# A LoRA adapter and an int8-corrected linear layer: the last eight x blocks transposed by DMA, V's row groups re-spaced, t split on GpSimd, and batch 0's loads moved ahead of G's stores

## The chip, the cores and the metric

The kernel runs on 1 core of one Trainium2 chip. The metric is the device time of one execution in microseconds (us), here given as the median of three runs and their extremes. Lower is better.

## The reference

`x` is (8, 512, 2048) f32: 8 batches of 512 tokens, so 32 blocks of 128 tokens. Two residual layers follow each other:

```
B_req, A_req = B[adapter_ids], A[adapter_ids]            # rank 16, one adapter per batch
x = x + einsum(bnr,bor->bno, einsum(bni,bri->bnr, x, B_req), A_req)
dW = einsum(i,ijk->jk, scale * wscale, wq) + dot(scale, wzp)      # wq: (8, 2048, 2048) int32
db = einsum(i,ij->j, scale * bscale, bq) + dot(scale, bzp)
x = x + einsum(bsi,oi->bso, x, weight + dW) + bias + db
```

## The kernel before

**What is computed.** The kernel builds V = identity + weight + dW once, transposes it onto the partitions, and writes both layers as one product: out = x V^T + t G, where t = x B^T has 16 columns and G = A^T V^T is a stack of 16 rows per batch. x and V are each kept as two f16 parts ("high" and "low"), so that one 512-column tile of one block is 16 x 3 = 48 f16 matmuls of 128x512 (`product_step`, L1389) and one more for the stack (`stack_product`, L1394). V has 16 row groups of 128 output rows. Groups 0 to 7 give the first half of the output columns, groups 8 to 15 the second half.

**The stages.** (1) Up to about 394 us: groups 0 to 7 of V are built, and the first 8 blocks get the first half of their columns. (2) The main stage, 394 to 987 us, which the change touches: the other 24 blocks (`MAIN`, numbered j = 0 to 23) get their first half of columns, two tiles each, and groups 8 to 15 of V are built alongside. (3) G's second half (two products at L1306). (4) `batch_again`: the four blocks of batch 0 get their second half, eight tiles from 1025 to 1111 us. (5) The other 28 blocks get their second half in pairs with Strassen's seven products. Stage 3 and the start of stage 4 are touched too.

**The main stage's order.** It is cut into 48 slots (`SLOTS`), one tile each, two per block. `main_steps[slot]` holds steps with a place `at` from 0 to 16, the position among the 16 product steps. All engines walk the same lists, in order, and take their own part of each step. The steps are:

- `x_abs`, `x_pow2`, `x_scaled`: absolute sums of the next block's x (ScalarE, L668), a power of two as scale (VectorE, L964 and `pow2`), and x scaled in place (ScalarE, L712).
- `x_turn`, four per block at 0, 3, 6, 9 of the odd slot: TensorE transposes four 128x128 f32 tiles into a PSUM bank (`group`, L1288), ScalarE copies the f16 high part out (L675), VectorE writes the low part (L960). `x_landed` makes TensorE wait for the fourth before the block's t product. After the fourth, ScalarE issues the load of the block after (`load_x`, L657).
- `t_parts`: after the t product (L1315, L1316) VectorE splits t into three bf16 parts (L1014 to L1027); `tt` at 8.5: TensorE transposes them (L1322), ScalarE copies them (L719) and stores the block's x parts and t (`keep`, L723, L725) for stages 4 and 5.
- `terms`, 16 per row group: VectorE adds one 128x1024 piece of one adapter's int32 wq (L980); SyncE loads the pieces into four buffers as they come free (L407). Then `v_abs`, `v_pow2`, `v_scaled` and four `v_turn` (TensorE transposes v_nat) in the group's turn slot. v_nat is a single buffer: SyncE loads the next group's weight (L415) only after the fourth `v_turn`.
- An evacuation of the tile before at each slot's start: ScalarE (L733), GpSimd multiplies by V's inverse scales (L531) and issues the store (L533).

```
BY_DMA = ()
ROW_SLOTS = SLOTS // ROWS
ROW_TURN, ROW_SCALE = 4, 3
X_TURN_AT, V_TURN_AT = (0, 3, 6, 9), (2, 5, 10, 13)
```

So the turn slots of the eight groups are 4, 10, 16, 22, 28, 34, 40, 46. A path for blocks in `BY_DMA` is written but unused: `x_high` (ScalarE writes the scaled f16 high part tile by tile), `x_low` (VectorE writes the low part), and then SyncE would issue two DMA transposes of 128x2048 f16 and the next load of x.

**SyncE after the main stage.** It loads A's parts (L445), stores G's second half in 12 transfers (`store_g`, L387), waits for them, and only then loads batch 0's blocks back (L457, L458). GpSimd waits for each half's six stores and loads the stack (L618, L620).

## Time and profile before

| | |
|---|---|
| median of 3 runs | 1650.21 us (1646.96 to 1651.51) |
| the profiled execution: its own time | 1651.43 us |
| its span, first to last instruction | 1649.7 us |
| TensorE busy | 1492.6 us (90%), granted clock 0.962 on average |
| VectorE, ScalarE, GpSimd busy | 966.1, 529.0, 371.1 us |
| HBM read, written | 226.05 MB, 73.18 MB |

The profiled execution took 1.2 us more than the median. 1.7 us of its time lie outside the span. A busy TensorE is not TensorE at its peak, since matmuls overlap and their ends are modelled: the pace is read from the starts of successive rows.

### The profile page before, as it was taken

To read this page: it belongs to the slowest core of one execution; us is meant where nothing else is said; L and a number is where in the kernel's file an instruction comes from. 1 tells how busy PE (TensorE), PEld (TensorE's weight loads), DVE (VectorE), ACT (ScalarE), POOL (GpSimd) and SP (SyncE) were. 2 spreads that over 40 slices of the span, in tenths; PEclk is the share of its full clock that TensorE was granted. 3 is DMA by queue.
4 is the path that set the end of the run, shared out by engine and by line. 5 is a ranking of instruction groups with operands and counts; after the bars stand their busy time and mean duration, and the time that the engine had idled before them with its cause. 6 is when DMAs were issued, how large, how long until landed. Compare 5 with 4: busy or idle time off the path is not lost.

```text
span 1649.7 us, 22735 instructions
## 1 busy us (share of the span) xinstructions
PE 1492.6 (90%) x8946; PEld 845.5 (51%) x8946; DVE 966.1 (59%) x1578; ACT 529.0 (32%) x832; POOL 371.1 (22%) x539
## 2 busy tenths in 40 slices
PE   0347898899999999999999995999999999999996
PEld 0336787777555555555555552444444444444442
DVE  2797676813554646454554637758566566666650
ACT  1464422223435343434435321212222222222220
POOL 2034353542111111111112110112212121222211
PEclk9757999999999999999999997999999999999998
DMA  8887788874676768585676723122222222232210
GB/s 253 285 321 279 274 299 312 285 294 162 220 258 230 253 214 280 193 281 213 227 264 224 257 90 107 58 106 87 97 80 83 91 83 79 87 98 97 93 64 25
DMA packets 91434, 301.12 MB, mean 183 GB/s; under 512 B 19657, under 2 KB 23195, under 8 KB 80192
## 3 DMA queue, kind: packets, MB, share of 16 engines
q1 hardware_dynamic: 60272, 188.00, 34.2%
q10 hardware_dynamic: 14768, 70.13, 11.4%
q0 software_dynamic: 16288, 41.55, 7.1%
q8 instruction: 70, 1.15, 0.3%
q14 instruction: 36, 0.29, 0.1%
HBM read 226.05 MB, written 73.18 MB: 181 GB/s over the span
## 4 chain that ended last, share of the span: by engine, by line
PE 78%; DMA 8%; DVE 5%; ACT 3%; issue 3%; POOL 1%; DVEq 1%; POOLq 0%; SPq 0%; ACTq 0%
PE acc L1389 32%; PE tr L1454 18%; PE acc L1454 13%; PE acc L1373 5%; PE tr L1288 5%; DMA wq_sb<-in_wq 5%; ACT xf L668 2%; PE g_ps L1306 1%; DVE v_nat L980 1%; PE misc L1315 1%; DMA half<-in_lora_a 1%; PE tr L1460 1%; DVE half L980 1%; DMA g_st<-xf 1%; PE acc L1394 1%
## 5 line engine op out<-in xcount | busy, mean ns | idle before, releaser
L1389 PE MATMUL acc<-vt,xt 128*128 128x512 f16 x2304 | 524.2, 379 | 0.0
L1389 PEld LDWEIGHTS acc<-vt,xt 128*128 128x128 f16 x2304 | 222.3, 98 | 233.5
L980 DVE SCALAR_TENSOR_TENSOR v_nat<-wq_sb,coef,v_nat 128x1024 f32<-128x1024 int32 x192 | 239.7, 1282 | 14.7 <-DMA wq_sb<-in_wq 14.4
L531 POOL TENSOR_TENSOR out_sb<-out_sb,v_inv 128x512 f32<-128x512 f32 (+1 forms) x88 | 89.3, 1015 | 646.8 <-ACT out_sb L733 646.7
L960 DVE TENSOR_TENSOR xt<-tr,xt 128x512 f16<-128x512 f32 x104 | 70.9, 689 | 171.4 <-ACT xt L675 171.4
L632 POOL TENSOR_TENSOR xt<-xt,v_inv 128x512 f32<-128x512 f32 x56 | 70.7, 1262 | 396.2 <-ACT xt L903 395.6
L1454 PE MATMUL tr<-vt,wq_sb 128*128 128x512 f16 x672 | 149.6, 379 | 0.8 <-issue 0.8
L1454 PE MATMUL acc<-half,wq_sb 128*128 128x512 f16 x672 | 149.6, 379 | 0.0
L1373 PE MATMUL acc<-vt,half 128*128 128x256 f16 x1152 | 132.8, 277 | 1.3 <-ACT out_sb L733 1.3
L1373 PEld LDWEIGHTS acc<-vt,half 128*128 128x128 f16 x1152 | 113.8, 99 | 17.3 <-ACT out_sb L733 2.3
L733 ACT ACTIVATE out_sb<-acc,x_sc 128x512 f32<-128x512 f32 (+1 forms) x80 | 47.9, 599 | 206.6 <-PE acc L1394 124.0
L1454 PEld LDWEIGHTS tr<-vt,wq_sb 128*128 128x128 f16 x672 | 65.5, 98 | 80.6 <-issue 1.3
L1454 PEld LDWEIGHTS acc<-half,wq_sb 128*128 128x128 f16 x672 | 65.7, 98 | 79.4
L1389 PE MATMUL acc<-half,xt 128*128 128x512 f16 x384 | 85.7, 384 | 16.4 <-DMA t_t<-t_stack 16.4
L980 DVE SCALAR_TENSOR_TENSOR half<-wq_sb,coef,half 128x1024 f32<-128x1024 int32 x64 | 83.6, 1331 | 25.8 <-DMA wq_sb<-in_wq 25.7
L675 ACT ACTIVATE xt<-tr 128x512 f16<-128x512 f32 x104 | 60.5, 593 | 98.9 <-PE tr L1288 98.9
L1288 PE MATMUL tr<-ident,x_nat 128*128 128x128 f32 x464 | 71.8, 287 | 18.4 <-ACT x_nat L712 18.4
L1288 PEld LDWEIGHTS tr<-ident,x_nat 128*128 128x128 f32 x464 | 70.4, 194 | 32.3 <-ACT x_nat L712 18.7
L1238 DVE TENSOR_TENSOR xf<-xf 128x512 f32<-128x512 f32 x56 | 83.9, 1537 | 0.0
L712 ACT ACTIVATE x_nat<-x_nat,x_sc 128x2048 f32<-128x2048 f32 x29 | 58.0, 2001 | 58.2 <-DVE x_sc L956 58.2
L1454 PE MATMUL tr<-vt,x_nat 128*128 128x512 f16 x336 | 74.8, 379 | 0.0
L1454 PE MATMUL acc<-vt,x_nat 128*128 128x512 f16 x336 | 74.8, 379 | 0.0
(193 smaller groups left out, 1825.4 us busy)
## 6 DMA issues: line engine op xcount, KB each, us to landing
wq_sb<-in_wq SPq DMA_DIRECT2D x256, 512.0 KB, 5.9
x_nat<-in_x ACTq DMA_DIRECT2D x29, 1024.0 KB, 6.6
xt_parts<-xt ACTq DMA_DIRECT2D x26, 1024.0 KB
wq_sb<-xt_parts SPq DMA_DIRECT2D x42, 512.0 KB, 4.2
out<-out_sb POOLq DMA_DIRECT2D x56, 256.0 KB, 3.2
out<-xt POOLq DMA_DIRECT2D x56, 256.0 KB, 3.1
v_nat<-in_weight SPq DMA_DIRECT2D x12, 1024.0 KB, 6.0
v_nat<-xt_parts SPq DMA_DIRECT2D x14, 512.0 KB, 4.0
```

The source lines that it names most:

```text
L531: pool.tensor_tensor(own, own, v_inv[:, cols], ALU.mult).then_inc(out_ready, 1)
L632: pool.tensor_tensor(own, own, v_inv[:, cols], ALU.mult).then_inc(pair_mult, 1)
L675: act.activation(dst, group_view(tr[bank]), ACT.Copy).then_inc(hi_done, 1)
L712: act.activation(place, place, ACT.Copy, scale=x_sc[:, scale_slot, 0:1]).then_inc(x_scaled, 1)
L733: act.activation(out_sb[:, parity, 0:size], acc[parity][:, 0:size], ACT.Copy, scale=inv).then_inc(acc_free, 1)
L960: dve.tensor_tensor(dst, group_view(tr[bank]), part_hi, ALU.subtract).then_inc(tr_free, 1)
L980: dve.scalar_tensor_tensor(dst, wq_sb[:, n % WQ_SLOTS, :], coef[:, 0, a:a + 1], dst, ALU.mult, ALU.add).then_inc(wq_used, 1)
L1238: dve.tensor_tensor(f_tile(2 + j), f_tile(2 + j), f_tile(j), ALU.subtract).then_inc(prep_step, 1)
L1288: last = pe.transpose(tr[bank][:, i * P:(i + 1) * P], by_tile[:, m * GROUP + i, :], ident[:])
L1373: pe.matmul(bank, xt_first[q][:, px, k, :], vt0[:, pv, k, step * GP:(step + 1) * GP], start=(k == 0 and s == 0), stop=False)
L1389: pe.matmul(bank[:], xt[:, slot, px, k, :], vt[half][:, pv, k, col:col + TILE], start=(k == 0 and s == 0), stop=False)
L1454: last = pe.matmul(bank[:], x_part[:, px, k, :], v_part(pv, k), start=(start and k == 0 and s == 0), stop=False, skip_group_check=True)
```

## The change

1. `BY_DMA` is now blocks 16 to 23. Their 32 `x_turn` steps are gone. ScalarE, not SyncE, issues their two DMA transposes and the load of the next block (`x_send`), at 11 of the block's last-but-one slot (for block 16 at 2 of slot 31).
2. `ROW_TURN` is now (4, 8, 14, 18, 24, 28, 36, 44), and the 16 terms of a group are spread evenly between the turn slots: 2.27 slots where turns are four slots apart, 4.27 for six, 6.27 for eight.
3. t of the main blocks is copied out of PSUM by ScalarE (`t_copy`) and split by six GpSimd instructions, as in stage 1, in place of seven on VectorE.
4. SyncE loads batch 0's first two blocks back before it stores G.

```diff
-        BY_DMA = ()
-        ROW_SLOTS = SLOTS // ROWS
-        ROW_TURN, ROW_SCALE = 4, 3
+        BY_DMA = tuple(range(16, MAIN))
+        ROW_TURN = (4, 8, 14, 18, 24, 28, 36, 44)
...
-                return [(late, 0.1, "x_abs"), (late, 6.5, "x_pow2"), (late, 7, "x_scaled")]
+                return [(late, 0.3, "x_abs"), (late, 6.5, "x_pow2"), (late, 7, "x_scaled")]
             if early(j):
-                return [(late - 1, 11.5, "x_abs"), (late, 0.5, "x_pow2"), (late, 1, "x_high"), (late, 5, "x_low")]
-            return [(late, 0.1, "x_abs"), (late, 6.5, "x_pow2"), (late, 7, "x_high"), (late, 11, "x_low")]
+                return [(late - 1, 11.5, "x_abs"), (late, 0.5, "x_pow2"), (late, 1, "x_high"), (late, 5, "x_low"), (late, 11, "x_send")]
+            return [(late, 0.3, "x_abs"), (late, 6.5, "x_pow2"), (late, 7, "x_high"), (late, 11, "x_low"), (late + 1, 2, "x_send")]
...
-            for slot, at, n in ROW_TERMS:
-                main_steps[row_slot(i, slot)].append((at if slot >= 0 or i else n, "terms", (ROWS + i, n)))
-            at_scale, at_turn = main_steps[row_slot(i, ROW_SCALE)], main_steps[row_slot(i, ROW_TURN)]
+            first, end = (ROW_TURN[i - 1] + 0.95 if i else 0.1), ROW_TURN[i] - 0.78
+            for n in range(PIECES):
+                at = first + (end - first) * n / PIECES
+                main_steps[int(at)].append((at % 1 * KB, "terms", (ROWS + i, n)))
+            at_scale, at_turn = main_steps[ROW_TURN[i] - 1], main_steps[ROW_TURN[i]]
...
+            for slot in range(2):
+                sp.wait_ge(kept[slot], 32 * KEPT_EACH)
+
+            def load_back(j):
+                sp.wait_ge(tile_done, P4_N0 + (j - 1) * COLS + 1)
+                sp.dma_start(xt[:, j % 2].rearrange("p s k c -> p (s k c)"), xt_dram[j]).then_inc(back_in[j % 2], 16)
+                sp.dma_start(t_t[:, j % 2, :], tt_dram[j]).then_inc(back_in[j % 2], 16)
+
+            for j in range(2):
+                load_back(j)
             for c in range(HALF // TILE):
                 store_g(sp, STEPS + c, slice(HALF + c * TILE, HALF + (c + 1) * TILE),
                         half_parts(c), g_out[c])
             for c in range(HALF // TILE):
                 sp.wait_ge(g_out[c], 16 * G_STORES)
...
+            for j in range(2, PER_BATCH):
+                load_back(j)
...
+                t_parts(FIRST + j, j % PER_BATCH)
                 for c in range(COLS):
...
+            def x_send(j):
+                act.wait_ge(x_lo_ok, sum(n <= j for n in BY_DMA))
+                act.wait_ge(tile_done, MAIN_N0 + 2 * (j - 2) + 3)
+                act.wait_ge(kept[j % 2], 32 * (1 + j // 2))
+                for part, own in enumerate((x_high, x_low[:])):
+                    act.dma_start_transpose(out=xt[:, j % 2, part], in_=own).then_inc(xt_in[j % 2], 16)
+                if j + 1 < MAIN:
+                    load_x(FIRST + j + 1)
```

ScalarE in the pair of slots of one late block. Before (x_nat is x as loaded, xt the transposed parts, tr a PSUM bank, xt_parts the store of the parts):

```order
L733 ACTIVATE out_sb<-acc,x_sc 128x512 [waits out_free1,tile_done]
L668 ACTIVATE xf,sums<-x_nat 128x1024 [waits x_in]
L668 ACTIVATE xf,sums<-x_nat 128x1024
L712 ACTIVATE x_nat<-x_nat,x_sc 128x2048 [waits x_scale]
L719 ACTIVATE t_t<-misc 99x128 [waits tt_done,kept0]
L723 DMA xt_parts<-xt 128x4096 [waits tt_ok]
L725 DMA t_stack<-t_t 99x128
L733 ACTIVATE out_sb<-acc,x_sc 128x512 [waits out_free0,tile_done]
L675 ACTIVATE xt<-tr 128x512 [waits tr_done,kept1]
```

Now, with the same two evacuations (L733):

```order
L733 ACTIVATE out_sb<-acc1,x_sc 128x512 [waits out_free1,tile_done]
L715 ACTIVATE t_both<-misc 128x32 [waits t_done,t_steps]
L825 ACTIVATE xf<-x_nat,x_sc 128x2048 [waits xt_in0,x_scale]
L719 ACTIVATE t_t<-misc 99x128 [waits tt_done,kept0]
L723 DMA xt_parts<-xt 128x4096 [waits tt_ok]
L725 DMA t_stack<-t_t 99x128
L833 DMA_TRANSPOSE xt<-xf 128x16x128 [waits kept1,tile_done,x_lo_ok]
L833 DMA_TRANSPOSE xt<-x_low 128x16x128
L651 DMA x_nat<-in_x 128x2048
L733 ACTIVATE out_sb<-acc0,x_sc 128x512 [waits out_free0,tile_done]
L662 ACTIVATE xf,sums<-x_nat 128x1024 [waits x_in]
L662 ACTIVATE xf,sums<-x_nat 128x1024
```

The store of the parts, the two transposes and the next load now stand in a row on ScalarE, and the sums of the next x stand a slot earlier, ahead of the next evacuation.

GpSimd at the first slot of the main stage, before (g_st is the stack of G's rows for a batch, v_inv V's inverse scales):

```order
L598 DMA g_st<-g_stack 96x512 [waits tile_done,gb_out,g_first_out]
L599 DMA g_st<-bias_stack 3x512
L598 DMA g_st<-g_stack 96x512
L599 DMA g_st<-bias_stack 3x512
L531 TENSOR_TENSOR out_sb<-out_sb,v_inv 128x512 [waits acc_free]
L533 DMA out_0<-out_sb 128x512 [waits out_ready]
```

Now:

```order
L591 DMA g_st<-g_stack 96x512 [waits tile_done,gb_out,g_first_out]
L592 DMA g_st<-bias_stack 3x512
L591 DMA g_st<-g_stack 96x512
L592 DMA g_st<-bias_stack 3x512
L534 TENSOR_TENSOR t_f<-t_both 128x16 [waits tt_done,t_copied]
L536 CAST t_st<-x_sc 128x3 [waits x_scale]
L538 CAST t_st<-t_f 128x48 [waits t_steps]
L540 TENSOR_TENSOR t_rest<-t_f,t_st 128x16 [waits t_steps]
L542 CAST t_st<-t_rest 128x32 [waits t_steps]
L544 TENSOR_TENSOR t_st<-t_rest,t_st 128x16 [waits t_steps]
L524 TENSOR_TENSOR out_sb<-out_sb,v_inv 128x512 [waits acc_free]
```

The split of t stands behind the evacuation of the tile before and, at each batch's first block, behind four loads. 

SyncE between the main stage and batch 0, before:

```order
L445 DMA wq_sb<-a_parts 128x4096 [waits wq_used]
L387 DMA g_stack<-wq_sb 8x16x512 [waits g_ok]
L387 DMA g_stack<-wq_sb 8x16x512 x5
L387 DMA g_stack<-wq_sb 8x16x512 [waits g_ok]
L387 DMA g_stack<-wq_sb 8x16x512 x5
L457 DMA xt<-xt_parts 128x4096 [waits kept1,kept0,tile_done,g_out1,g_out0]
L458 DMA t_t<-t_stack 99x128
```

Now:

```order
L433 DMA wq_sb<-a_parts 128x4096 [waits wq_used]
L440 DMA xt<-xt_parts 128x4096 [waits tile_done,kept1,kept0]
L441 DMA t_t<-t_stack 99x128
L440 DMA xt<-xt_parts 128x4096 [waits tile_done]
L441 DMA t_t<-t_stack 99x128
L383 DMA g_stack<-wq_sb 8x16x512 [waits g_ok]
L383 DMA g_stack<-wq_sb 8x16x512 x5
```

The first two blocks' loads no longer wait for G's stores (g_ok and g_out are set by them). The third block's load does.

## Rows read from the trace of the kernel before

**Rows 1.** One window of the main stage, all engines

```profile
core 0: us, PE busy (x) PEld busy (x) DVE busy (x) ACT busy (x) POOL busy (x), PEclk, DMA share, GB/s
543.00:617.00 74.00, 73.63 (x461) 40.02 (x459) 38.98 (x84) 31.28 (x47) 13.03 (x17) 1.00 0.70 239
```

**Rows 2.** Timeline of TensorE, first two slots: start, us, engine, line

```profile
394.69 0.18 PE L1315 MATMUL misc<-bt,xt 128*128 128x32 f16 x1
...
406.14 0.60 PE L1288 MATMUL tr<-ident,x_nat 128*128 128x128 f32 x4
406.58 2.10 PE L1389 MATMUL acc<-vt,xt 128*128 128x512 f16 x9
...
418.49 0.18 PE L1315 MATMUL misc<-bt,xt 128*128 128x32 f16 x1
```

**Rows 3.** Timeline of TensorE behind the main stage

```profile
998.52 10.52 PE L1306 MATMUL g_ps<-half,wq_sb 128*128 128x512 f16 x48 [1.07 <-DVE v_nat L1033]
1025.41 12.04 PE L1389 MATMUL acc<-half,xt 128*128 128x512 f16 x48 [16.38 <-DMA t_t<-t_stack]
```

**Rows 4.** Timeline of SyncE and of GpSimd there

```profile
1000.95 16.37 SPq L387 DMA_DIRECT2D g_stack<-wq_sb  x12
1020.13 0.32 SPq L457 DMA_DIRECT2D xt<-xt_parts  x1
...
1007.95 0.54 POOL L620 DMA_DIRECT2D g_st<-g_stack  x1 [17.11 <-DMA g_stack<-wq_sb]
```

**Rows 5.** Waits in the main stage: who for whom, us, times, longest

```profile
PE misc L1315 <- DVE xt L960: 2.6, 6, 0.7
```

**Rows 6.** Transfers of one tile: us to landing min/median/max (x_nat, then v_nat); chain

```profile
DMA to landing us min/median/max: 4.8/6.3/7.9
...
DMA to landing us min/median/max: 5.9/6.0/7.0
...
22.11 14.14 DMA half<-in_lora_a
```

**Rows 7.** Groups by form: sums and scaling of x, term, on ScalarE and VectorE

```profile
L980 DVE SCALAR_TENSOR_TENSOR v_nat<-wq_sb,coef,v_nat 128x1024 f32<-128x1024 int32 x30 | 37.4, 1278 | 0.0
L668 ACT ACTIVATE xf<-x_nat 128x1024 bf16<-128x1024 f32 x10 | 10.6, 1057 | 3.0 <-DMA x_nat<-in_x 2.4
L712 ACT ACTIVATE x_nat<-x_nat,x_sc 128x2048 f32<-128x2048 f32 x5 | 10.0, 2002 | 12.0 <-DVE x_sc L956 12.0
```

**Rows 8.** Timelines at the first turn slot (VectorE, TensorE); weight loads on SyncE

```profile
435.51 0.29 DVE L985 TENSOR_TENSOR v_nat<-v_nat,ident 128x128 f32<-128x128 f32 x1
...
443.13 0.19 PE L1315 MATMUL misc<-bt,xt 128*128 128x32 f16 x1 [0.68 <-DVE xt L960]
...
L415 SPq DMA_DIRECT2D v_nat<-in_weight x7: 327/328/328, 454.4 to 899.7; - x7
```

**Rows 9.** Windows of 5 us, all engines, columns as in rows 1

```profile
405.00:410.00 5.00, 5.00 (x29) 2.90 (x27) 2.08 (x3) 1.77 (x3) 1.76 (x2) 1.00 0.99 370
```

**Rows 10.** Chain that ended last: product starts of two blocks' first slots

```profile
568.46 5.20 PE acc L1389 x24
...
693.00 5.20 PE acc L1389 x24
```

**Rows 11.** Timeline of GpSimd in those two slots and in stage 1

```profile
569.92 0.58 POOL L533 DMA_DIRECT2D out<-out_sb  x1 [0.30 <-POOL out_sb L531]
...
696.62 0.52 POOL L599 DMA_DIRECT2D g_st<-bias_stack  x1
...
107.46 0.22 POOL L541 TENSOR_TENSOR t_f<-t_both 128x16 f32<-128x16 f32 x1 [8.46 <-ACT t_both L802]
...
110.74 1.12 POOL L551 TENSOR_TENSOR t_st<-t_rest,t_st 128x16 bf16<-128x16 f32 x1
...
126.28 0.22 POOL L541 TENSOR_TENSOR t_f<-t_both 128x16 f32<-128x16 f32 x1 [1.44 <-ACT t_both L802]
...
127.45 0.22 POOL L551 TENSOR_TENSOR t_st<-t_rest,t_st 128x16 bf16<-128x16 f32 x1
```

More of the change, by code:

```diff
@@ L435, in _ @@
                         load_weight(i[0] + 1, v_nat[:], main_group[kind, i] + 1)
-                    elif kind == "x_low":
-                        sp.wait_ge(x_lo_ok, sum(n <= i for n in BY_DMA))
-                        sp.wait_ge(tile_done, MAIN_N0 + 2 * (i - 2) + 3)
-                        sp.wait_ge(kept[i % 2], 32 * (1 + i // 2))
-                        for part, own in enumerate((x_high, x_low[:])):
-                            sp.dma_start_transpose(out=xt[:, i % 2, part], in_=own).then_inc(xt_in[i % 2], 16)
-                        if i + 1 < MAIN:
-                            sp.dma_start(x_nat[:], x_v[FIRST + i + 1]).then_inc(x_in, 16)
             sp.wait_ge(wq_used, 2 * ROWS * PIECES)
@@ L451, in _ @@
                 sp.wait_ge(g_out[c], 16 * G_STORES)
-            for slot in range(2):
-                sp.wait_ge(kept[slot], 32 * KEPT_EACH)
-            for j in range(PER_BATCH):
-                sp.wait_ge(tile_done, P4_N0 + (j - 1) * COLS + 1)
-                sp.dma_start(xt[:, j % 2].rearrange("p s k c -> p (s k c)"), xt_dram[j]).then_inc(back_in[j % 2], 16)
-                sp.dma_start(t_t[:, j % 2, :], tt_dram[j]).then_inc(back_in[j % 2], 16)
+            for j in range(2, PER_BATCH):
+                load_back(j)
             def part(blk, first):
@@ L533, in store_tile, with t_parts @@
                 pool.dma_start(dst, own).then_inc(out_free[parity], 16)
-            def t_parts(q):
+            def t_parts(q, x_scale_slot):
                 thrice = t_f[:].rearrange("p (u r) -> p u r", u=1).to_broadcast([P, 3, RANK])
@@ L542, in t_parts @@
                 pool.wait_ge(x_scale, q + 1)
-                pool.tensor_copy(t_st[:, 6 * RANK:STACK], x_sc[:, q, 0:1].to_broadcast([P, 3]))
+                pool.tensor_copy(t_st[:, 6 * RANK:STACK], x_sc[:, x_scale_slot, 0:1].to_broadcast([P, 3]))
                 pool.wait_ge(t_steps, T_POOL * q + 1)
@@ L570, in _ @@
                 if kind == "t_parts":
-                    t_parts(i)
+                    t_parts(i, i)
                 elif kind == "v_parts":
@@ L715, in x_hi, with t_copy @@
                 hi(g, bank, dst[:, 0, m * GROUP:(m + 1) * GROUP, :])
+            def t_copy(q):
+                if q:
+                    act.wait_ge(t_steps, T_POOL * (q - 1) + 1)
+                act.wait_ge(t_done, q + 1)
+                act.activation(t_both[:], t_ps, ACT.Copy).then_inc(t_copied, 1)
             def tt_copy(q, slot):
@@ L798, in _ @@
                 elif kind == "t_copy":
-                    if i:
-                        act.wait_ge(t_steps, T_POOL * (i - 1) + 1)
-                    act.wait_ge(t_done, i + 1)
-                    act.activation(t_both[:], t_ps, ACT.Copy).then_inc(t_copied, 1)
+                    t_copy(i)
                 elif kind == "tt":
@@ L843, in main @@
                             x_to_high(i)
+                        elif kind == "x_send":
+                            x_send(i)
+                        elif kind == "t_parts":
+                            t_copy(FIRST + i)
                         elif kind == "tt":
@@ L1010, in v_lo @@
                 lo(g, bank, vt[half][:, 1, ks, bass.ds(o, P)], vt[half][:, 0, ks, bass.ds(o, P)])
-            def t_parts(q, slot):
-                dve.wait_ge(t_done, q + 1)
-                dve.tensor_copy(t_lo[:], t_ps[:, 0:RANK])
-                dve.drain()
-                dve.tensor_tensor(t_f[:], t_ps[:, RANK:2 * RANK], t_lo[:], ALU.add)
-                dve.drain()
-                thrice = t_f[:].rearrange("p (u r) -> p u r", u=1).to_broadcast([P, 3, RANK])
-                twice = t_rest[:].rearrange("p (u r) -> p u r", u=1).to_broadcast([P, 2, RANK])
-                dve.tensor_copy(t_st[:, 0:3 * RANK].rearrange("p (u r) -> p u r", u=3), thrice)
-                dve.tensor_copy(t_st[:, 6 * RANK:STACK], x_sc[:, slot, 0:1].to_broadcast([P, 3]))
-                dve.drain()
-                dve.tensor_tensor(t_rest[:], t_f[:], t_st[:, 0:RANK], ALU.subtract)
-                dve.drain()
-                dve.tensor_copy(t_st[:, 3 * RANK:5 * RANK].rearrange("p (u r) -> p u r", u=2), twice)
-                dve.drain()
-                dve.tensor_tensor(t_st[:, 5 * RANK:6 * RANK], t_rest[:], t_st[:, 3 * RANK:4 * RANK],
-                                  ALU.subtract).then_inc(t_split, 1)
             def g_parts(n, bank, whole, rest, parts):
@@ L1135, in main @@
                         if kind == "t_parts":
-                            t_parts(FIRST + i, i % PER_BATCH)
                             dve.tensor_copy(x_inv[:, FIRST + i:FIRST + i + 1], x_sc[:, i % PER_BATCH, 1:2])
```

4 lines of the change are left out of this document (removed).

## Prediction

> **What bounds the kernel now.** I read the windows of the main stage first. TensorE is busy for 73.6 of 74.0 us at full granted clock, while VectorE and ScalarE are busy for 39 and 31 us, and the DMA engines for 0.70 of the time [rows 1]. So only what TensorE issues, or waits for, sets this stage's end. Its timeline shows no gaps between rows: a block's first slot runs from 394.69 to 406.14 (11.45 us) and its second to 418.49 (12.35 us) [rows 2], so a block takes 23.8 us. Behind the main stage the same timeline has one large hole: batch 0's first tile waits 16.38 us for its t from DRAM and then runs its 48 matmuls in 12.04 us, where the 48 of the product before took 10.52 [rows 3]. The waits list gives TensorE only 2.6 us on the low parts of x in the whole stage [rows 5]. The change touches these two places.
>
> **The loads ahead of G's stores.** SyncE issues the 12 stores of G from 1000.95 to 1017.3, waits for them, and issues batch 0's first load at 1020.13 [rows 4]. Without that wait the first block's load needs only that its buffer is free, which is so one tile before the main stage ends, and the second's only the stage's end at 987. Both land, at the 6.3 us of a 1 MB load of x [rows 6], before the second product of G ends at about 1009. What is late next is the stack: the first tile's last matmul needs G from DRAM. Its load is issued at 1007.95 already now [rows 4], and the matmul stands 10.4 us behind 1009, so nothing waits. The stores move back by four issues of about 0.3 us [rows 4], which happen while SyncE waits for G anyway. The third block's load now stands behind the stores, but is allowed only after two tiles. The hole goes whole, **-16.4 us**, and the tile after it runs at the pace of the others, 12.04 - 10.4 = **-1.6 us**. The bounds are -18 and, if half of it returned, -9.
>
> **The transposes leave TensorE.** A group of four starts at 406.14 and the product after it at 406.58 [rows 2], so it costs 0.44 us. Eight blocks of four groups are 32: **-14.1 us**. TensorE also waits at some blocks for the fourth low part; a third of 2.6 us [rows 5] is **-1 us**, as far as no new wait takes its place.
>
> **What takes their place.** The chain of one late block is: its x lands, two sums (2 x 1.06 and the reading of the results, some 2.5 us), the power of two (five tiny instructions, some 1.2 us), the high part (2.0 us as the scaling of the same size), the low part (twice a term's size, 2.5 us), all from [rows 7], then two transposes and the next load. A pair of slots without transposes is 23.8 - 4 x 0.44 = 22.0 us. From the pair's start: evacuation and t copy 1.2 (an estimate), high part 3.2, low part by 6 or 7 (it can stand behind one term), the store of the block's parts, then the transposes at 7.1. x must have landed, and its 2.5 us of sums be over, by the next pair's first evacuation at 22.2, because the sums stand ahead of it on ScalarE: that leaves 12.6 us for the transposes and the load together. For the pair of transposes, 2 x 0.5 MB, the trace has no row. Its nearest is the 1 MB load, 6.3 us, and with that as price and 6.3 us more for the load the sum is 12.6: it just fits. Above lies the gather of A's 1 MB in small pieces, 14.14 us [rows 6]; below, nothing excludes that load and transposes overlap, so 3 us. I take 6.3, since both move whole rows, and with it **+4 us**: the store of 1 MB stands right ahead of them, two V groups still load alongside, and block 16 enters this chain without a head start. Bounds: 0 and +50 (the rival below).
>
> The Trainium skill (DMA: Bandwidth & Descriptors, Latency and other measured facts) has a DMA transpose at an effective 261 GB/s in one kernel; an estimate from it is 4 us for the pair, and by it this term would be 0. No row here can show it yet.
>
> **V's denser groups.** Three groups (turns at 8, 18, 28) now have four slots between turns, 13.7 + 12.35 + 11.45 + 12.35 = 49.9 us, where the first of them, the turn slot, is 11.45 + 4 x 0.44 and some 0.5 for V's scales. Inside, the weight load is issued 454.4 - 443.1 = 11.3 us into the turn slot and lands 6.0 us later [rows 6, 8], at 17.3. The last sum (435.8) came 7.3 us before 443.13, and TensorE still waited 0.68 [rows 8]; so it must come by 49.9 - 6.6 = 43.3. Sixteen terms are 20.5 us on VectorE [rows 7], and five low parts and a power of two add some 4.5 (estimates: a low part, with half a term's columns, 0.65; five tiny instructions 1.2): it fits in 26 us. The DMA engines must carry 12 pieces of wq (6.3 MB), an x load, a store of parts (1.05 MB each) and two output tiles (0.5 MB) in the same 26 us, 8.9 MB. The best 5 us shown moved at 370 GB/s with the engines busy for 0.99 [rows 9]: 24 us. The 239 GB/s at a busy share of 0.70 in rows 1 come to 341 at full share and to 307 at a share of 0.9: 26 and 29 us. So between 0 and 3.3 us per group; I take 1.7: **+5 us**. Bounds: 0 and +15. Groups six or eight slots apart had room before and have it now.
>
> **t's split on GpSimd.** VectorE loses seven instructions per block; it was not the bound, so this is 0. On GpSimd the split stands behind the evacuation of the tile before, whose store is issued until 570.50 when the product began at 568.46 [rows 10, 11]: 2.0 us in. TensorE wants the result 5.2 us in (the 24 matmuls of rows 10). In stage 1 the six instructions took from 1.4 us (126.28 to 127.67) to 4.4 us (107.46 to 111.86) [rows 11]. So 3.1 us are free: mostly nothing, 1.3 us at the worst. At a batch's first block four more loads are issued ahead, until 697.14 where the product began at 693.00 [rows 10, 11]: 4.1 us in, so TensorE waits 0.3 to 3.3 us, six times. Where the slot holds V's turns, the split is wanted about 0.9 later. I take 1 us at each of the six: **+6 us**. Bounds: 0 and +25.
>
> The rule that speaks against this move is in the Trainium skill (SBUF — State Buffer, SBUF: two separate sides): a VectorE instruction with two SBUF inputs and a GpSimd one that reads SBUF lock each other out for a whole instruction. The trace agrees: the same small instruction took 0.22 us once and 1.12 us another time [rows 11].
>
> **The sum.** 1651.4 - 18.0 - 14.1 - 1 + 4 + 5 + 6 = 1633.3 us, against the profiled execution's own time, which is 1.2 above the median of the runs: **1632 us**. About 0.3%, 5 us, is what a measurement of this kernel can tell from no change.
>
> **The rivals.**
>
> *Everything is covered (17%).* The pair of transposes lands within 6 us, V's sums within 43. Then only the gains count: 1617 us. For it: each bound above starts at 0. Against: three separate places must all fit with 0 to 3 us to spare.
>
> *The DMA engines become the bound (11%).* The dense groups get 307 GB/s or less and are 4 to 5 us late each, and the two late groups are pushed by the transposes: +11 on the forecast, 1643 us. For it: 0.99 busy in a window already at less load [rows 9]. Against: 0.70 over a whole cycle [rows 1].
>
> *GpSimd's split is late at most blocks (9%).* With terms no longer held up by t on VectorE, they run on into the time of the split, and two or three of six instructions wait for a term of 1.28 us: 4.4 us, as at 107.46, in 16 slots without V turns, 1.3 us each: +16, 1648 us. This is what the lock rule of the Trainium skill (SBUF — State Buffer) would give if it struck at most blocks.
>
> *The transposes are slow (11%), the case that ends slower.* All else equal, a block's chain is 2.5 + 1.2 + 2.0 + 2.5 + 6.3 = 14.5 us plus the pair T; above T = 7.5, each us adds one us to each of the last seven blocks, as x_send, the load and the sums follow each other in one queue and the evacuation waits behind the sums. At T = 14.1 that is 7 x 6.6 = 46 us more: 1678 us. It is slower than before from T = 10.6 on. For it: the trace has no row of a transpose; ScalarE issues it too, and if its issue takes microseconds, not the 0.32 of a plain one [rows 4], the same holds. In a sentence of its own: the Trainium skill (DMA: Bandwidth & Descriptors, Queues, rings and completion order) has descriptors of one queue start in order, so the load stands behind the pair.
>
> That the change does less than it says I leave at 2%, at about 1650: TensorE's order has 8 x 16 transposes fewer, but G's stack could prove late.
>
> **How the numbers follow.** The forecast, with one or two of the three small costs, has 50% (1622 to 1642). Faster by over 0.3% (below 1645) are forecast, full cover, most of the DMA-bound case and a little of GpSimd's: 0.50 + 0.17 + 0.09 + 0.04 = 0.80. Slower (above 1655) is the slow transpose, 0.11 with a little of GpSimd's dropped. The rest, 0.09, is the same. The range 1616 to 1649 leaves out the slow transposes and the tails.
>
> **What would show it.** Right: no wait over 1 us at the first tile of batch 0, whose start follows the second G product; no transposes of x after slot 29; a transpose pair landing within 8 us of its issue; TensorE's waits on the transposed t at the batches' first blocks only; VectorE's last term of a dense group about 6.6 us before the turn slot. Wrong: TensorE waiting at the t product of blocks 17 to 23 for a DMA; terms waiting for wq over 2 us a group; an idle ScalarE ahead of the sums of x with the evacuation behind them late.

## The result and the profile after

| | before | changed |
|---|---|---|
| median | 1650.86 us (1646.96 to 1652.46, 4 runs) | 1686.95 us (1680.12 to 1694.01, 4 runs) |
| span of the profiled execution | 1649.7 us | 1692.3 us |

The change makes the kernel slower: ratio 1.0223, 95% interval 1.0176 to 1.0269. The forecast was 1632 us. The time is 38 us above the upper end of the range and beyond the rival with slow transposes (1678). One of its two gains came in full, the other was swallowed. The profiled execution of the changed kernel is the slowest of its four, so its rows add up to 42.6 us more than before, where the medians differ by 36.1.

**The loads ahead of G's stores did what was forecast.** The timeline of TensorE, filtered to the stack products (the last matmul of each tile) and to rows with a wait, at the end of the main stage:

```profile
1047.37 0.38 PE L1385 MATMUL acc<-g_st,t_t 99*128 99x512 bf16 x1
1059.19 10.52 PE L1297 MATMUL g_ps<-half,wq_sb 128*128 128x512 f16 x48 [1.07 <-DVE v_nat L1025]
```

The 16.38 us wait that stood behind this row before [rows 3] is gone: 32.53 us pass from this last stack product of the main stage to batch 0's first (50.57 before), 18.0 less.

**The main stage became 60.3 us longer** (592.1 us from the stack product just ahead of its first tile to that of its last tile before, 652.4 now): 26.8 us in its first 31 tiles and 33.5 behind them, where 32 groups of transposes are gone. Most of the second part is two tiles: the first tile of block 16 takes 36.84 us, where an undisturbed one takes 11.45, and that of block 20 takes 28.75, where an undisturbed tile with V's turns takes 13.7. The first tiles of blocks 18 and 22 lose 4.4 and 3.4 us; those of blocks 17, 19, 21 and 23 at most 0.5. The waits list for TensorE in this stage (total us, times, longest):

```profile
PE misc L1313 <- POOL t_st L544: 22.7, 8, 9.6
PE misc L1306 <- issue: 12.2, 1, 12.2
PE misc L1306 <- DMA bt<-b_parts: 8.5, 1, 8.5
PE acc L1385 <- ACT t_t L719: 8.2, 3, 3.9
```

The first is the split of t on GpSimd. "issue" is the wait for block 16's transposes, and the third stands at block 20, as the next rows show. Before, TensorE waited 2.6 us for low parts of x in the whole stage [rows 5], and for none of these. ScalarE around block 16, from its timeline (in brackets the idle time before and what ended it):

```profile
805.00 0.69 ACT L733 ACTIVATE out_sb<-acc,x_sc 128x512 f32<-128x512 f32 x1 [2.81 <-PE acc L1385]
805.77 2.79 ACTq L833 DMA_TRANSPOSE xt<-xf  x1
808.59 5.69 ACTq L833 DMA_TRANSPOSE xt<-x_low  x1
814.31 0.60 ACTq L651 DMA_DIRECT2D x_nat<-in_x  x1
830.27 1.06 ACT L662 ACTIVATE xf<-x_nat 128x1024 bf16<-128x1024 f32 x1 [24.59 <-DMA x_nat<-in_x]
...
833.79 3.80 ACT L825 ACTIVATE xf<-x_nat,x_sc 128x2048 f16<-128x2048 f32 x1 [0.49 <-DVE x_sc L966]
845.42 0.28 ACT L719 ACTIVATE t_t<-misc 99x128 bf16<-99x128 bf16 x1 [7.83 <-PE misc L1313]
```

Three things can be read here. The two issues hold ScalarE for 8.5 us, not for the 0.32 of a plain one. The load of the next x behind them takes 16.0 us from issue to its first reader, where it took 6.3 [rows 6]; over all late blocks its median is 5.5, so this is a matter of block 16. And the high part takes 3.80 us, the taken price being 2.0. TensorE's side, with GpSimd's of the same block under it:

```profile
827.73 0.19 PE L1306 MATMUL misc<-bt,xt 128*128 128x32 f16 x1 [12.19 <-issue]
...
844.98 0.34 PE L1313 MATMUL misc<-ident_b,t_st 128*99 128x128 bf16 x1 [9.63 <-POOL t_st L544]
```

```profile
836.88 0.52 POOL L592 DMA_DIRECT2D g_st<-bias_stack  x1
837.42 0.23 POOL L534 TENSOR_TENSOR t_f<-t_both 128x16 f32<-128x16 f32 x1
837.59 0.19 POOL L536 CAST t_st<-x_sc 128x3 bf16<-128x3 f32 x1
837.72 3.59 POOL L538 CAST t_st<-t_f 128x48 bf16<-128x48 f32 x1
841.38 1.15 POOL L540 TENSOR_TENSOR t_rest<-t_f,t_st 128x16 f32<-128x16 f32 x1
842.60 1.12 POOL L542 CAST t_st<-t_rest 128x32 bf16<-128x32 f32 x1
843.80 1.12 POOL L544 TENSOR_TENSOR t_st<-t_rest,t_st 128x16 bf16<-128x16 f32 x1
```

and VectorE's low part of the next x:

```profile
837.62 3.64 DVE L1120 SCALAR_TENSOR_TENSOR x_low<-x_nat,x_sc,xf 128x2048 f16<-128x2048 f32 x1 [2.09 <-ACT xf L825]
```

The pair of transposes was there 22.0 us after its first issue (805.77 to 827.73). Then the evacuation, which stood on ScalarE behind the sums of the late x, held GpSimd's store, its four loads and t's split back. The split took 7.5 us where it took 1.4 to 4.4 [rows 11]: one cast of it lasted 3.59 us, and ended within 0.1 us of VectorE's low part, which ran beside it. The windows of the same stretch:

```profile
core 0: us, PE busy (x) PEld busy (x) DVE busy (x) ACT busy (x) POOL busy (x), PEclk, DMA share, GB/s
...
820.00:825.00 5.00, 0.00 (x0) 0.00 (x0) 0.00 (x0) 0.00 (x0) 0.00 (x0) 0.50 1.28 116
```

In these 5 us no engine computes, the DMA engines are busy throughout (the view prints a share above 1), and they move 116 GB/s, against 370 at a share of 0.99 before [rows 9].

The eight pairs of transposes landed 21.8, 12.8, 10.8, 8.5, 16.0, 12.1, 10.3 and 6.8 us after their first issue, blocks 16 to 23. At block 20 TensorE stood still from 936.5. The pair was there at 940.8, but something else came later. The two issues (2.88 and 8.95 us, from 924.80) and the next load's had held ScalarE, and with it an evacuation, until 937.40. GpSimd's multiplication waited for that, its load of B's part (bt) stands behind the multiplication, and TensorE waited for B's part. GpSimd's rows and TensorE's:

```profile
938.16 1.15 POOL L524 TENSOR_TENSOR out_sb<-out_sb,v_inv 128x512 f32<-128x512 f32 x1 [17.92 <-ACT out_sb L733]
...
940.19 0.54 POOL L503 DMA_DIRECT2D bt<-b_parts  x1
```

```profile
945.03 0.21 PE L1306 MATMUL misc<-bt,xt 128*128 128x32 f16 x1 [8.50 <-DMA bt<-b_parts]
```

### The profile page after: what moved, and what is told of

It reads as the page before. It is cut to its first block, busy times and chain, and to the rows that moved or that the text cites. A ratio compares the mean times of both kernels' runs of the same rounds, so it can differ in the third digit from the quotient of the medians.

```text
span 1692.3 us, 22366 instructions
## 1 busy us (share of the span) xinstructions
PE 1494.6 (88%) x8818; PEld 831.7 (49%) x8818; DVE 945.9 (56%) x1386; ACT 529.1 (31%) x824; POOL 422.8 (25%) x683
## 4 chain that ended last, share of the span: by engine, by line
PE 63%; DMA 14%; DVE 7%; ACT 4%; issue 3%; ACTq 3%; POOL 3%; DVEq 1%; POOLq 0%; SPq 0%
PE acc L1380 21%; PE tr L1445 17%; PE acc L1445 13%; DMA wq_sb<-in_wq 8%; PE acc L1364 5%; PE tr L1279 3%; ACTq L833 3%; DMA x_nat<-in_x 3%; PE g_ps L1297 2%; DVE v_nat L990 2%; ACT xf L662 1%; DMA v_nat<-in_weight 1%; ACT xf L825 1%; DVE x_low L1120 1%; DVE half L990 1%
## 5 line engine op out<-in xcount | busy, mean ns | idle before, releaser
L1380 PE MATMUL acc<-vt,xt 128*128 128x512 f16 x2304 | 535.1, 386 | 0.0
L1380 PEld LDWEIGHTS acc<-vt,xt 128*128 128x128 f16 x2304 | 226.1, 100 | 249.5 <-issue 16.6
L990 DVE SCALAR_TENSOR_TENSOR v_nat<-wq_sb,coef,v_nat 128x1024 f32<-128x1024 int32 x192 | 246.5, 1314 | 69.7 <-DMA wq_sb<-in_wq 40.9
L524 POOL TENSOR_TENSOR out_sb<-out_sb,v_inv 128x512 f32<-128x512 f32 (+1 forms) x88 | 94.5, 1074 | 628.9 <-ACT out_sb L733 628.8
L733 ACT ACTIVATE out_sb<-acc,x_sc 128x512 f32<-128x512 f32 (+1 forms) x80 | 47.9, 599 | 238.3 <-PE acc L1385 108.0
L974 DVE TENSOR_TENSOR tot<-sums 128x1 f32<-128x1 f32 x32 | 5.0, 157 | 146.9 <-ACT xf L662 146.9
L662 ACT ACTIVATE xf<-x_nat 128x1024 bf16<-128x1024 f32 x58 | 61.3, 1057 | 78.1 <-DMA x_nat<-in_x 67.7
L970 DVE TENSOR_TENSOR half<-tr,half 128x512 f16<-128x512 f32 x56 | 36.4, 686 | 85.6 <-ACT half L669 85.3
L970 DVE TENSOR_TENSOR xt<-tr,xt 128x512 f16<-128x512 f32 x72 | 48.4, 686 | 56.0 <-ACT xt L669 56.0
L1445 PE MATMUL tr<-half,v_nat 128*128 128x512 f16 x336 | 74.8, 379 | 0.0
```

The costliest lines, as they stand in the source:

```text
L524: pool.tensor_tensor(own, own, v_inv[:, cols], ALU.mult).then_inc(out_ready, 1)
L662: s = act.activation(junk, src[:, h * PIECE:(h + 1) * PIECE], ACT.Abs, bias=c0[:] if done is v_abs else 0.0, accum_out=sums[:, col + h:col ...
L733: act.activation(out_sb[:, parity, 0:size], acc[parity][:, 0:size], ACT.Copy, scale=inv).then_inc(acc_free, 1)
L970: dve.tensor_tensor(dst, group_view(tr[bank]), part_hi, ALU.subtract).then_inc(tr_free, 1)
L990: dve.scalar_tensor_tensor(dst, wq_sb[:, n % WQ_SLOTS, :], coef[:, 0, a:a + 1], dst, ALU.mult, ALU.add).then_inc(wq_used, 1)
L1380: pe.matmul(bank[:], xt[:, slot, px, k, :], vt[half][:, pv, k, col:col + TILE], start=(k == 0 and s == 0), stop=False)
```

## The experiments

Each run is set against the kernel before, measured beside it on the same chip: runs 1 to 4, 5 to 8 and 9 to 12 form three groups. Where runs of different groups are compared, differences of the ratios are taken times 1650 us, "by ratio".

**1. The loads alone** (base of the next three):

```diff
+            for j in range(2):
+                load_back(j)
             for c in range(HALF // TILE):
                 store_g(...)
...
-            for j in range(PER_BATCH):
+            for j in range(2, PER_BATCH):
+                load_back(j)
```

> The kernel before with one part of the change: batch 0's first two loads ahead of G's stores. The stretch from the main stage's last stack product to the next stack product fell from 50.57 to 32.53 us when the whole change was made. If that gain is the loads' own, this kernel takes 18 us less than the one before, about 1632.5, with the main stage at 592 us. Rival: the gain hung on the main stage ending later or on the lighter VectorE; then less than 10 us is gained. It is the base for the next three, each of which adds one part to it.

Measured: 1631.39 us, ratio 0.9895 (0.9877 to 0.9913), so 17.3 us less by ratio, 18.4 by medians. The stretch between the stack products is 32.53 us here too. The gain is the loads' own. This is also the fastest kernel of the study that computes everything.

**2. Plus V's denser groups** (on run 1, with the change's even spread of terms):

```diff
-        ROW_SLOTS = SLOTS // ROWS
-        ROW_TURN, ROW_SCALE = 4, 3
+        ROW_TURN = (4, 8, 14, 18, 24, 28, 36, 44)
```

> The loads ahead plus V's new turn slots and terms, t still split on VectorE, all x turned on TensorE. Theory V: the excess of the first 30 slots (26.8 us) lies at slots 6 to 8, 16 to 18 and 26 to 28, ahead of and in the three dense turn slots, because the DMA engines and VectorE are full there; then this kernel takes 18 to 25 us more than the loads alone (some 1652), nearly all at these slots. Rival T: the split on GpSimd made the waits there (some were for t_st and t_t); then this kernel takes 0 to 6 us more (the +5 of the prediction, 1637).

Measured: 1647.03 us, 0.9985 (0.9969 to 1.0001): 15.6 more than the loads alone. The tiles in the three dense places are long: 15.4 and 14.1 us ahead of the turn slot 8, and again ahead of 18 and 28. VectorE in one of them:

```profile
465.86 2.55 DVE L987 SCALAR_TENSOR_TENSOR v_nat<-wq_sb,coef,v_nat 128x1024 f32<-128x1024 int32 x2 [2.58 <-DMA wq_sb<-in_wq]
468.33 0.17 DVE L1021 COPY t_lo<-misc 128x16 f32<-128x16 f32 x1
...
469.83 2.56 DVE L987 SCALAR_TENSOR_TENSOR v_nat<-wq_sb,coef,v_nat 128x1024 f32<-128x1024 int32 x2
472.92 1.28 DVE L987 SCALAR_TENSOR_TENSOR v_nat<-wq_sb,coef,v_nat 128x1024 f32<-128x1024 int32 x1 [0.53 <-DMA wq_sb<-in_wq]
474.12 0.15 DVE L971 TENSOR_TENSOR tot<-sums 128x1 f32<-128x1 f32 x1
```

and what TensorE waits for:

```profile
469.91 0.26 PE L1329 MATMUL misc<-ident_b,t_st 128*99 128x128 bf16 x1 [1.48 <-DVE t_st L1034]
477.45 0.39 PE L1401 MATMUL acc<-g_st,t_t 99*128 99x512 bf16 x1 [2.10 <-ACT t_t L718]
```

The terms wait 2.6 us for wq, though the DMA engines are not full over this group (a share of 0.81 and 286 GB/s from 452 to 478 us). t's split stands behind them, so the transpose of t waits; x's power of two (`tot`, L971) stands behind three terms more, ScalarE's scaling of x (2 us) behind that, and its copy of t behind the scaling, so the stack product waits too. V's own deadline, on which the forecast had worked, is hardly missed: the turn slots 8, 18 and 28 take 13.70, 14.47 and 15.01 us, where an undisturbed one takes 13.7.

**3. Plus t's split on GpSimd** (on run 1):

```diff
+                t_parts(FIRST + j, j % PER_BATCH)
                 for c in range(COLS):
```

> The loads ahead plus t's split on GpSimd, V's row groups as before, all x turned on TensorE. Theory V: the split costs a few us at slot 0 and at some first blocks of batches where GpSimd issues four loads, 5 to 8 us in all (1639). Rival T: it is late at most blocks, because VectorE's two-input instructions hold GpSimd's up, and costs 16 us or more (1648).

Measured: 1642.43 us, 0.9954 (0.9934 to 0.9975): 11.0 more than the loads alone. The waits stand at first blocks of batches, 1.53, 3.84, 2.22 and 2.77 us; the longest:

```profile
501.83 0.35 PE L1313 MATMUL misc<-ident_b,t_st 128*99 128x128 bf16 x1 [3.84 <-POOL t_st L544]
510.07 0.38 PE L1385 MATMUL acc<-g_st,t_t 99*128 99x512 bf16 x1
```

```profile
500.00:505.00 5.00, 3.17 (x9) 1.25 (x10) 0.53 (x1) 0.41 (x2) 1.55 (x6) 0.60 0.89 309
505.00:510.00 5.00, 5.00 (x18) 2.00 (x17) 0.00 (x0) 0.00 (x0) 0.00 (x0) 0.71 0.35 139
```

The tile takes 18.45 us instead of 11.45: 3.84 of the 7.0 are the wait, and behind it the granted clock (0.60 and 0.71, third column from the end) is below full.

**4. Plus the DMA transposes** (on run 1):

```diff
+        BY_DMA = tuple(range(16, MAIN))
+            def x_send(j):
...
+                for part, own in enumerate((x_high, x_low[:])):
+                    act.dma_start_transpose(out=xt[:, j % 2, part], in_=own).then_inc(xt_in[j % 2], 16)
+                if j + 1 < MAIN:
+                    load_x(FIRST + j + 1)
```

> The loads ahead plus the last eight blocks transposed by DMA from ScalarE, V's row groups as before, t split on VectorE. Theory A: ScalarE's queue is held some 8.5 us per block by the two issues, the first pair takes some 20 us to land, and the high and low parts cost 3.7 us each; against 14 us gained on TensorE that leaves 15 to 25 us more than the loads alone (some 1652), with single waits of 8 us or more at slots 32 and 40. Rival: the transposes hurt only together with a late split on GpSimd and V's dense groups; alone they gain 5 to 14 us (1618 to 1627).

Measured: 1701.25 us, 1.0323 (1.0292 to 1.0354): 69.9 more than the loads alone, and 16.5 more by ratio than the whole change. That is about three to five times what theory A gave, and the rival had a gain. Single waits of TensorE at t products reach 18.4 us:

```profile
800.14 0.19 PE L1322 MATMUL misc<-bt,xt 128*128 128x32 f16 x1 [14.05 <-issue]
828.28 0.21 PE L1322 MATMUL misc<-bt,xt 128*128 128x32 f16 x1 [4.51 <-DMA xt<-x_low]
894.87 0.21 PE L1322 MATMUL misc<-bt,xt 128*128 128x32 f16 x1 [18.38 <-DMA xt<-x_low]
```

```profile
867.99 2.13 ACTq L832 DMA_TRANSPOSE xt<-xf  x1
870.14 6.72 ACTq L832 DMA_TRANSPOSE xt<-x_low  x1
876.89 0.78 ACTq L650 DMA_DIRECT2D x_nat<-in_x  x1
877.77 0.69 ACT L732 ACTIVATE out_sb<-acc,x_sc 128x512 f32<-128x512 f32 x1 [13.37 <-issue]
898.23 1.06 ACT L661 ACTIVATE xf<-x_nat 128x1024 bf16<-128x1024 f32 x1 [19.77 <-DMA x_nat<-in_x]
```

The pair issued at 867.99 is there at 894.87, 26.9 us later; the x behind it 21.3 us after its own issue, the longest of this run (median 6.4). ScalarE computed nothing for 13.4 us ahead of the evacuation, and 9.7 of these went to the three issues.

**5. Plain copies in place of the transposes** (on run 4):

```diff
-act.dma_start_transpose(out=xt[:, j % 2, part], in_=own)
+act.dma_start(xt[:, j % 2, part].rearrange("p k c -> p (k c)"), own)
```

> The kernel of the fourth run (loads ahead plus DMA transposes, 1701) with the two transposes of each late block replaced by plain DMA copies of the same 0.5 MB each, issued at the same place of ScalarE's queue; x of these blocks stays untransposed, which leaves that part of the computation out. Theory A (the transpose itself is what is dear: 2 to 14 us to issue, 7 to 20 us to land, and the load of the next x behind it in the queue): the issues take about 0.4 us, the copies land in 3 to 6 us, the waits of 14 to 18 us go, and the 14 us gained on TensorE stay: 1617 to 1630. Rival (the longer chain of sums, high and low part and load is what is late): 1670 or more, with waits of over 5 us left at most of the late blocks.

Measured: 1627.51 us, 0.9876 (0.9848 to 0.9903); x of these blocks stays untransposed. With the same bytes from the same place of the same queue 74 us go by ratio: the loss is the transposes'. But only 3 us (by ratio, the intervals overlap) of the 14 gained on TensorE are left over the loads alone. Two waits, 4.8 us for B's part (its load stands on GpSimd behind a late store) and 2.5 for the stack, make their tiles 7.6 and 2.9 us longer than their like; the tile behind the second is 1.5 longer, and the turn slot 46 is 1.8 longer. So even transposes at the pace of plain copies would not have brought the forecast: with V's 14.9 and t's 5.6 us of the runs below, an estimate by adding is 1650.

**6. The load of x ahead of the transposes** (on run 4, the same queue):

```diff
                 act.wait_ge(x_lo_ok, sum(n <= j for n in BY_DMA))
+                if j + 1 < MAIN:
+                    load_x(FIRST + j + 1)
...
                     act.dma_start_transpose(out=xt[:, j % 2, part], in_=own).then_inc(xt_in[j % 2], 16)
-                if j + 1 < MAIN:
-                    load_x(FIRST + j + 1)
```

> The kernel of the fourth run with the load of the next block's x issued ahead of the two transposes, in the same queue. Theory A1 (the load waits behind transposes that are still under way; it landed up to 21 us after its issue): the load lands 6 to 8 us after x_low is written, at the price of a later transpose; 25 to 45 us of the 70 come back, 1655 to 1675. Rival A2 (each block's pair of transposes takes about a block's time by itself, or ScalarE's busy queue is the loss): less than 10 us come back, over 1690.

Measured: 1712.97 us, 1.0389 (1.0368 to 1.0410), slower than run 4 by 11 us by ratio. Theory A1 falls. The load lands in 5.9 us (median), but the issues of the transposes behind it took 21.6 us of ScalarE at block 16 (7.73 and 13.88) and up to 25.8 later.

**7. The transposes issued from SyncE** (on run 4; the load of x stays on ScalarE, right behind the low part):

```diff
-                    act.dma_start_transpose(out=xt[:, j % 2, part], in_=own).then_inc(xt_in[j % 2], 16)
+                    elif kind == "x_send":
...
+                            sp.dma_start_transpose(out=xt[:, i % 2, part], in_=own).then_inc(xt_in[i % 2], 16)
```

> The transposes of the fourth run issued from SyncE, and the load of the next x from ScalarE as soon as the low part is written. Theory A2 (ScalarE's queue, held 5 to 18 us per block by the two issues, delays the evacuation and the sums): the evacuations of the even slots are no longer late and most of the 70 us go, below 1650. Theory A1 (only the load's place counts): within 8 us of the run with the load first. Rival A3 (V's terms wait for wq behind SyncE's slow issues, or the transposes land late wherever they are issued): 1680 or more.

Measured: 1660.82 us, 1.0070 (1.0046 to 1.0093): 42 us of the 70 come back by ratio. Away from ScalarE's queue the transposes cost less than half. How much of the 42 is the freed ScalarE, and how much that SyncE's loads now wait behind the issues and leave the DMA engines to the transposes, this run does not separate. TensorE is released 13.8 and 13.2 us after a first issue:

```profile
794.90 0.19 PE L1324 MATMUL misc<-bt,xt 128*128 128x32 f16 x1 [9.27 <-issue]
821.35 0.19 PE L1324 MATMUL misc<-bt,xt 128*128 128x32 f16 x1 [2.97 <-DMA xt<-x_low]
```

```profile
781.08 8.47 SPq L435 DMA_TRANSPOSE xt<-xf  x1
789.61 3.17 SPq L435 DMA_TRANSPOSE xt<-x_low  x1
...
808.10 6.86 SPq L435 DMA_TRANSPOSE xt<-xf  x1
```

What is left, 29 us over the loads alone, is this landing time and the loads of wq and of the weight, which now stand behind SyncE's 12 us of issues: VectorE waits 48 us for them in these tiles.

**8. GpSimd's four loads behind t's split** (on run 3):

```diff
+                t_parts(FIRST + j, j % PER_BATCH)
                 if j % PER_BATCH == 0:
...
-                t_parts(FIRST + j, j % PER_BATCH)
```

> The kernel of the third run (loads ahead plus t's split on GpSimd, 1642) with the four loads of the stack at a batch's first block issued behind t's split, no longer ahead of it. Theory Q (the 11 us come from GpSimd's 2.1 us of issues ahead of the split, at batches' first blocks alone, and from the clock that falls after each wait): 8 to 11 us come back, 1631 to 1635, no wait over 1 us on t_st. Rival L (GpSimd's instructions locked out by VectorE's terms make the split late): less than 5 us come back.

Measured: 1633.50 us, 0.9911 (0.9885 to 0.9938): 7 us come back by ratio, a little under the 8 expected; the interval touches that of run 3, but the trace is clear: no wait for t_st over 0.25 us is left, where run 3 had 10.4 us of them. One wait of 1.9 us for the stack came in its place, at slot 8. Theory Q holds: what cost time was the order in GpSimd's queue. With V's terms at their old spacing a lock by VectorE delays nothing that TensorE waits for.

**9 and 10. Dense groups with half the bytes, or half the adds** (on run 2):

```diff
+                    w = PIECE // 2 if isinstance(r, int) and r >= ROWS else PIECE
-                    sp.dma_start(wq_sb[:, n % WQ_SLOTS, :],
-                                 wq_v[a, bass.ds(r, 1), :, h * PIECE:(h + 1) * PIECE].rearrange(
+                    sp.dma_start(wq_sb[:, n % WQ_SLOTS, 0:w],
+                                 wq_v[a, bass.ds(r, 1), :, h * PIECE:h * PIECE + w].rearrange(
```

(run 9; run 10 cuts the operands of VectorE's terms with the same `w` and leaves the loads. Both leave half of the sums out.)

> The kernel of the second run (V's denser groups, 1647, 15.6 us over the loads alone) with the loads of wq in the main stage cut to half their columns; VectorE still adds full pieces, half of them old data, so half of the sums are left out of the computation. Theory D (the terms of a dense group are late because wq's transfers and the weight's saturate the DMA engines; x's power of two and t's split, which stand behind the terms in VectorE's queue, are late with them): 10 to 15 us come back, 1632 to 1637, and the waits for t_st and t_t at slots 6 to 8, 16 to 18 and 26 to 28 go. Rival Q (VectorE's own time, 20.5 us of terms in the 26 us window, is what is short): less than 5 us come back.

> The kernel of the second run with each term of the main stage adding only half of its piece's columns (half of the sums are left out), all loads as they were. Theory D: the terms wait for the same loads; less than 5 us come back, 1642 or more. Rival Q: 10 to 15 us come back, 1632 to 1637. If both this run and the one before it give most back, the two compete in one chain and neither alone is the bound.

Measured: 1632.25 us with half the bytes, 0.9908 (0.9889 to 0.9927), 12.7 back by ratio of V's 14.9; 1637.53 us with half the adds, 0.9924 (0.9905 to 0.9943), 10.1 back. The intervals of the two overlap. VectorE's waits for wq between 445 and 770 us, in run 2, run 9 and run 10 (us, times, longest):

```profile
DVE v_nat L987 <- DMA wq_sb<-in_wq: 14.5, 10, 3.7
```

```profile
DVE v_nat L988 <- DMA wq_sb<-in_wq: 3.2, 3, 2.0
```

```profile
DVE v_nat L988 <- DMA wq_sb<-in_wq: 36.5, 26, 4.8
```

Both give most back, as loads and adds are one chain, but the wait for wq goes only with the bytes. With half the adds VectorE merely waits longer for the same loads. Theory D had said that half the adds would give less than 5 back; that part of it missed. So the dense groups are late by loads and adds together, and neither alone is the bound. Whether the loads are held by the DMA engines' pace or by having only four buffers is not shown.

**11. The whole change without t's move** (`t_parts` as before, on VectorE):

> The whole change but for t's split, which stays on VectorE. The parts alone cost 15.6 us (V), 11.0 (t) and 69.9 (transposes) over the loads alone, 96.5 together, while the whole change costs 55.6. Theory R (V's last two groups, spread over eight slots each, halve the transfers of wq beside the transposes and take some 40 us off their price): 1670 to 1685. Rival S (it is the split on GpSimd that helps the transposes, since VectorE's queue is free for the low part): 1700 to 1720.

Measured: 1682.49 us, 1.0189 (1.0161 to 1.0217). Theory R's time holds and S's does not: beside V's dense-first spread the transposes cost 33.7 us by ratio (runs 2 and 11), not 70.6 (runs 1 and 4). That it is the lighter traffic of V's last groups is R's reading, which run 12 supports. t's move adds 5.6 us to it, the difference to the whole change; the intervals of these two overlap.

**12. Run 4 with half the bytes of wq** (the edit of run 9, which leaves half of the sums out):

> The kernel of the fourth run (DMA transposes from ScalarE, V's row groups as before, 1701) with the loads of wq in the main stage cut to half their columns (half of the sums are left out). Theory C (a pair of transposes lands in 16 to 24 us because wq's transfers share the DMA engines with it): the pairs land in 10 to 14 us, and 25 to 45 us come back, 1655 to 1675. Rival O (the transposes' own pace and the issues on ScalarE set it): less than 10 us come back, 1690 or more.

Measured: 1647.78 us, 0.9996 (0.9979 to 1.0013): 54 us of the 70 come back by ratio, more than theory C had asked. The median of the low part's transpose, from its own issue to landing, in run 4 and here:

```profile
xt<-x_low ACTq DMA_TRANSPOSE x8, 14.8
```

```profile
xt<-x_low ACTq DMA_TRANSPOSE x8, 10.1
```

TensorE is released 17.9 us after the first issue at block 16 and 12.3 to 12.9 at three others; in run 4 it was up to 26.9. The issues are shorter too: 4.6 to 8.9 us a pair, where run 4 had up to 18.2. The first 31 tiles take what they took (382.8 us, 382.9 in run 1), so the gain lies in the late blocks, whose pairs landed 6.9 to 17.8 us after their first issue, against 9.6 to 26.9 in run 4; how much of it came by way of VectorE's terms is not separated.

## Why the prediction was wrong

By ratio, the change is −17.3 (loads, run 1) +14.9 (V, run 2) +33.7 (transposes beside V, run 11) +5.6 (t, the rest) = +36.9 us. The forecast's terms, one by one:

- **The loads ahead of G's stores, −18.0: right**, with its mechanism (no wait at batch 0's first tile; 32.53 or 32.52 us here and in all twelve runs).
- **The transposes leave TensorE, −14.1: right as a term.** A late block's second tile runs at the pace of 10.58 us where it took 12.35.
- **The late blocks' chain, +4: the step that failed.** The net of the transposes beside V was +33.7, and without the 14.1 gained (the 1 us of low-part waits aside) their price was 48, at the end of the bounds of 0 to 50; in run 4 it was 85, outside them. The text took 6.3 us for the pair, "since both move whole rows". In the changed kernel only block 23's pair came near it, with 6.8 us; the others took 8.5 to 21.8, those of run 4 9.6 to 26.9 and those from SyncE 9.4 to 15.3. The sum had no term for the issues: two of 2 to 14 us each hold back the evacuation, and with it GpSimd's store, the stack, B's part and t's split. The high and the low part were mis-sized as well: 3.8 and 3.6 us for 2.0 and 2.5.
- **The rival with slow transposes** named the long landing and, in a sentence, the long issue, but got 11%. Its net for the transposes, 50 − 15.1 = 34.9, is close to the measured 33.7, and the 9 us by which the time passed its 1678 are V's. That its size fits is in part luck. It had 6.6 us at each of the last seven blocks; in the changed kernel the loss stands at block 16 (25.4 us), where the pair had no head start, and at block 20 (15.0), where the pair was some 4 us late and B's part, behind the held evacuation, 8.5. Its break-even is also off: by its own 1632 and seven blocks it lies at T = 10.1, not 10.6; and its room of 7.5 us for the pair leaves out the evacuation and the store of the parts, with which the chain of the main sum had 6.3.
- The forecast priced traffic on the DMA engines for V's groups, and for the transposes only named it. Run 12 shows it there: with half of wq's bytes 54 us go.
- **V's denser groups, +5: the size was off, 14.9**, at the upper bound of 15. A stream that just fits was the right worry (runs 9 and 10: bytes and adds in one chain), but the deadline that was tested, the last sum, was the wrong one. Ahead of it, small instructions behind the terms in VectorE's queue were late: t's split and x's power of two.
- **t's split on GpSimd, +6 for the first blocks of batches: mechanism right** (run 8); alone it measured 9.7 by ratio, as the tile with the longest wait also lost 3.2 us to the lower clock behind it, and 5.6 beside the rest. At block 16 of the whole change the lock struck on top of it, where the low part ran.

The Trainium skill (DMA: Bandwidth & Descriptors, Latency and other measured facts) has the 261 GB/s from which the prediction's estimate of 4 us for the pair came. This case does not bear it out: the fastest pair of all runs took 6.8 us, 154 GB/s over 1.05 MB with the issues in it, and at blocks 16 to 22 none took less than 8.5. The Trainium skill (DMA: Bandwidth & Descriptors, Queues, rings and completion order) has it that a DMA engine serves its queues in turn, packet by packet. Run 12 is in keeping with that: 10.1 us for 14.8 once the other queue carried half. The Trainium skill (SBUF — State Buffer, SBUF: two separate sides) has a VectorE instruction with two SBUF inputs and a GpSimd one that reads SBUF exclude each other for a whole instruction. The trace agrees, with the 3.59 us of a cast on GpSimd beside VectorE's 3.64 us low part.

How long a pair takes with little beside it, block 23 shows, which has no load of x behind it: in the changed kernel and in run 11 V's loads are over by then, and its pair took 6.8 us in both; in run 4 the last of wq is loaded some 5 us ahead and A's 1 MB alongside, and it took 13.9. Pairs of plain copies took 5.8 to 8.5 us (run 5). Left open is why an issue lasts 2 us at one time and 14 at another. It was longer with a 1 MB load ahead in the queue (run 6) and shorter with less traffic (run 12), but no run isolated it. The parts above are differences of runs with other parts present, and their sum fits the whole because the last of them is taken as the rest.

## What to carry to other kernels

A transfer of a kind that the trace has never shown should be priced by its issue as well as by its landing, and by its landing beside the traffic that it will meet, and everything behind it on the issuing engine counts, down to the store that another engine sends after it; with no row at all for it, a rival in which it runs at less than half the pace of a plain load deserves more than one chance in ten. When a stream of work is made denser, look at the small instructions that stand behind it in the same queue, not only at the stream's own deadline. And the part of this change worth keeping was the smallest edit: 17 us for moving four loads ahead of stores that they need not wait for.

## What the hardware showed

- A DMA transpose of 128x2048 f16 from SBUF to SBUF held its issuing engine for 1.8 to 14.4 us (0.5 to 1.4 for a plain copy of the same tile in run 5).
- In the last pair of run 4, with V's loads nearly over, the two queues' records for 1012 to 1034 us read:

```profile
q10 hardware_dynamic: 4414, 2.12, 49.5%
q1 hardware_dynamic: 256, 1.44, 21.3%
```

  (queue: packets, MB, share of 16 engines). The first is ScalarE's: 2.12 MB are the pair and the 1 MB store of the parts ahead of it. It took 10.9 us of all 16 engines. At the 370 GB/s of [rows 9] the store is about 2.8 of these, so the pair is about 8 us of full DMA time, an estimate, in packets of 256 bytes on average.
- A pair of such transposes landed 6.8 us after its first issue with no load of V or x beside it (block 23 of the changed kernel and of run 11), and 8.5 to 26.9 us after it at the other blocks of these two and of run 4; a pair of plain copies 5.8 to 8.5 us (run 5).
- A wait of 3.84 us on TensorE cost 7.0 (run 3): the engine stood still until 501.83, and in the 5 us windows from 500 and from 505 the granted clock was 0.60 and 0.71 on average, between its levels of 1.2 and 2.4 GHz.
